# A second score matmul against a residual of Q, with the softmax scale moved into Q, in a transformer layer

### Which function is being tuned?

```python
q1, k1 = (x @ Wq1.T), (x @ Wk1.T)      # 16 heads, rank 4
q2, k2 = (x @ Wq2.T), (x @ Wk2.T)      # 16 heads, rank 8
A1 = einsum('bnhr,bmhr->bhnm', q1, k1)
A2 = einsum('bnhr,bmhr->bhnm', q2, k2)
logits = A1 * A2 * SCALE               # SCALE = 32 ** -0.5, causal mask
x = x + (softmax(logits) @ v) @ Wo.T + bo        # of layernorm(x)
x = x + (silu(n @ wg.T) * (n @ wu.T)) @ wd.T     # n = layernorm(x)
```

### Which lines change?

The scale leaves the exponential and goes into Q33 as its rounding to float32. Its rounding error, C_LO, times Q33 makes a second tile, Q33lo, one for each parity of the head pair; VectorE writes it once for each pair after the chain of DMAs. Each of pass B's score matmuls is followed by a second one with the same K33 block and Q33lo, which adds to the same PSUM region. In the layernorms the variance takes a correction of epsilon; the second layernorm also takes a small correction of the int8 scale, by one ScalarE row operation and four one-row matmuls.

```diff
@@ projections
-            S.op("vector", lambda e, c=c: e.tensor_mul(Q33[c], exsc, pbig2),
+            S.op("vector", lambda e, c=c: e.scalar_tensor_tensor(
+                Q33[c], exsc, S_HI, pbig2, ALU.mult, ALU.mult),
@@ passA_chain
             chain["gather_mark"][c] = ld_c.v
+            lob = c % 2
+            S.op("vector", lambda e, c=c, lob=lob: e.tensor_scalar_mul(
+                Q33lo[lob], Q33[c], C_LO),
+                waits=W((ld_c, chain["gather_mark"][c]),
+                        (s_pe, chain.get("lo_used", [0, 0])[lob])), inc=s_dve)
+            chain.setdefault("lo_ready", {})[c] = s_dve.v
@@ passB_gen, for each of the two heads hh
                             K33[c][base:base + 33, kc * 128:(kc + 1) * 128],
                             Q33[c][base:base + 33, q0 + off:q0 + 512],
-                            start=True, stop=l),
+                            start=True, stop=False),
                             waits=W((ld_c, gather_mark), (ld_k33, k33ones_done),
                                     (s_act, max(stB["exp"][slot], proj_act_done))) if hh == 0 else (),
+                            inc=s_pe)
+                        S.op("tensor", lambda e, c=c, base=base, kc=kc, sreg=sreg, q0=q0, hh=hh,
+                             off=off, l=(not diag): e.matmul(
+                            sreg[:, hh * 512 + off: (hh + 1) * 512],
+                            K33[c][base:base + 33, kc * 128:(kc + 1) * 128],
+                            Q33lo[c % 2][base:base + 33, q0 + off:q0 + 512],
+                            start=False, stop=l),
+                            waits=W((s_dve, chain["lo_ready"][c])) if hh == 0 else (),
                             inc=s_pe)
@@
-                            Pt[slot], sreg, AF.Exp, scale=SCALE),
+                            Pt[slot], sreg, AF.Exp),
@@ emit_ln
-        S.op("vector", lambda e: e.tensor_sub(var, e2, ms), waits=W((s_act, ms_done)), inc=s_dve)
+        eps_lo = float(np.float64(EPS) - np.float64(np.float32(EPS)))
+        S.op("vector", lambda e, b=eps_lo: e.scalar_tensor_tensor(var, e2, b, ms, ALU.add, ALU.subtract),
+             waits=W((s_act, ms_done)), inc=s_dve)
...
+        if rstd_row_lo:
+            qlo = float(np.float64(QSCL) - np.float64(np.float32(QSCL)))
+            S.op("vector", lambda e: e.memset(Mbf[0:1, :], 1.0), inc=s_dve)
+            onesbf_done = s_dve.v
+            S.op("scalar", lambda e, qlo=qlo: e.mul(rrb_sb[0:1, 0:2048], rstd, qlo),
+                 waits=W((s_act, rstd_done)), inc=s_act)
+            rstdlo_done = s_act.v
...
+            if rstd_row_lo:
+                S.op("tensor", lambda e, c0=c0, c1=c1: e.matmul(
+                    pbig2[:, c0:c1], Mbf[0:1, :], rrb_sb[0:1, c0:c1], start=False, stop=True),
+                    waits=W((s_act, rstdlo_done), (s_dve, onesbf_done)), inc=s_pe)
```

More of the change, by code:

```diff
@@ L15 @@
 SCALE = float((R1 * R2) ** -0.5)
+S_HI = float(np.float32(SCALE))
+C_LO = float(np.float32(np.float64(SCALE) / np.float64(S_HI) - 1.0))
 QSCL = float(1.0 / (127.0 * 127.0))
@@ L113, in host_weights @@
     d["ones_row2048"] = np.ones((1, 2048), BF)
+    d["zeros_row2048"] = np.zeros((1, 2048), BF)
     d["onescol_bf"] = np.ones((128, 16), BF)
@@ L133 @@
     ("Eq1", [128, 1024], BF16), ("Ek1", [128, 1024], BF16), ("E2", [128, 1024], BF16),
-    ("ones_row2048", [1, 2048], BF16), ("onescol_bf", [128, 16], BF16),
+    ("ones_row2048", [1, 2048], BF16), ("zeros_row2048", [1, 2048], BF16), ("onescol_bf", [128, 16], BF16),
     ("onesrow_f32", [1, 128], F32), ("onesrow_scaled", [1, 128], F32),
@@ L185, in build @@
     ln2stat = sb("ln2stat", [128, 16384], BF16, CC + 28672)
+    Q33lo = [sb(f"Q33lo_{i}", [128, 2048], BF16, 131584 + i * 4096) for i in range(2)]
     D = 147456
@@ L262, in build, with emit_ln @@
     wv_loaded = ld_wv.v
-    def emit_ln(src_chunks, stat_bf, dst_bf, rstd_row_lhs, first_wait, per_cc_waits=None, psum_gate=0, sqbs=None):
+    def emit_ln(src_chunks, stat_bf, dst_bf, rstd_row_lhs, first_wait, per_cc_waits=None, psum_gate=0, sqbs=None, rstd_row_lo=None):
         sq_mark = {0: 0, 1: 0}
@@ L313, in emit_ln @@
                 waits=W((s_act, ms_done)), inc=s_pe)
-            S.op("tensor", lambda e, c0=c0, c1=c1: e.matmul(
-                pbig2[:, c0:c1], rstd_row_lhs, rstd[:, c0:c1], start=True, stop=True),
+            S.op("tensor", lambda e, c0=c0, c1=c1, l=(not rstd_row_lo): e.matmul(
+                pbig2[:, c0:c1], rstd_row_lhs, rstd[:, c0:c1], start=True, stop=l),
                 waits=W((s_act, rstd_done)), inc=s_pe)
+            if rstd_row_lo:
+                S.op("tensor", lambda e, c0=c0, c1=c1: e.matmul(
+                    pbig2[:, c0:c1], Mbf[0:1, :], rrb_sb[0:1, c0:c1], start=False, stop=True),
+                    waits=W((s_act, rstdlo_done), (s_dve, onesbf_done)), inc=s_pe)
         bc_done = s_pe.v
@@ L485, in build @@
                  "acc_free": [0, 0],
-                 "gather_mark": {}, "mm": 0}
+                 "gather_mark": {}, "mm": 0, "lo_used": [0, 0], "lo_ready": {}}
         def passA_gen(c):
@@ L544, in passA_chain @@
             chain["gather_mark"][c] = ld_c.v
+            lob = c % 2
[4 more added lines that the diff above has]
+            chain.setdefault("lo_ready", {})[c] = s_dve.v
         def passB_gen(c):
             gather_mark = chain["gather_mark"][c]
+            chain.setdefault("lo_used", [0, 0])
             for qc in range(4):
@@ L561, in passB_gen @@
                         S.op("tensor", lambda e, c=c, base=base, kc=kc, sreg=sreg, q0=q0, hh=hh,
-                             off=off, w=w, l=(not diag): e.matmul(
+                             off=off: e.matmul(
                             sreg[:, hh * 512 + off: (hh + 1) * 512],
@@ L594, in passB_gen @@
                                 Pt[slot][:, hh * 512 + off: (hh + 1) * 512],
-                                sreg[:, hh * 512 + off: (hh + 1) * 512], AF.Exp, scale=SCALE),
+                                sreg[:, hh * 512 + off: (hh + 1) * 512], AF.Exp),
                                 waits=W((s_pe, max(smark, ptr))) if hh == 0 else (), inc=s_act)
@@ L611, in passB_gen @@
                 pv_done = s_pe.v
+                chain.setdefault("lo_used", [0, 0])[c % 2] = s_pe.v
                 for hh in range(2):
@@ L732, in build @@
                            per_cc_waits=[(s_dve, mk_) for mk_ in resid_mark],
-                           psum_gate=resid_done, sqbs=[g_s, sq2_sb])
+                           psum_gate=resid_done, sqbs=[g_s, sq2_sb], rstd_row_lo=True)
         if "xn2" in taps:
```

### What did one profiled run look like?

The page is one execution under the profiler, slowest core; times in us unless marked ns, Lnnn a source line. Parts: engine busy times, 40 slices in busy tenths (PEclk is TensorE's granted clock), DMA queues, the critical chain, the costliest instruction groups (busy, mean ns, idle before and its releaser), DMA issues.

```text
span 2136.1 us, 16444 instructions; the slowest of 8 cores (2118.9 to 2136.1 us)
## 1 busy us (share of the span) xinstructions
PE 1520.0 (71%) x5696; PEld 516.1 (24%) x5696; DVE 755.4 (35%) x1343; ACT 570.1 (27%) x684; POOL 43.0 (2%) x82
## 2 busy tenths in 40 slices
PE   1446762268586785859768586667829999999994
PEld 0112220011121221212112121112304444444442
DVE  1342223545354453534535354003461132132131
ACT  1302220024434334444434344441301101100100
POOL 0000000000000000000000000000000101000100
PEclk9667775555555555555555555557959999999997
DMA  7010002000000000000000000004103303303303
GB/s 212 0 15 1 0 0 43 0 1 1 1 1 0 1 1 1 1 1 1 0 1 1 1 1 0 1 0 132 55 0 45 55 1 55 59 6 50 60 0 157
DMA packets 21121, 51.38 MB, mean 24 GB/s; under 512 B 7200, under 2 KB 7202, under 8 KB 17842
## 3 DMA queue, kind: packets, MB, share of 16 engines
q0 software_dynamic: 14704, 23.86, 7.3%
q1 hardware_dynamic: 6338, 26.48, 3.5%
HBM read 65.47 MB, written 8.39 MB: 35 GB/s over the span
## 4 chain that ended last, share of the span: by engine, by line
PE 61%; DVE 17%; ACT 10%; DMA 5%; issue 4%; SPq 1%; DVEq 0%; ACTq 0%; POOL 0%; POOLq 0%
PE pbig L602 9%; PE pbig L779 8%; PE pbig L814 8%; PE pbig L795 8%; PE pbig L498 7%; DVE tscratch L520 7%; PE pbig L562 6%; PE pbig L428 3%; PE pbig L692 3%; PE pbig L572 2%; ACT Pt L588 2%; PE pbig L508 2%; DVE Mpos L524 2%; ACT rb_sb L641 2%; DVE Mpos L516 2%
## 5 line engine op out<-in xcount | busy, mean ns | idle before, releaser
L588 ACT ACTIVATE Pt<-pbig 128x1024 bf16<-128x1024 f32 x224 | 229.2, 1023 | 463.5 <-PE pbig L602 291.0
L602 PE MATMUL pbig<-Pt,V_aug 128*65 128x512 bf16 (+3 forms) x640 | 295.7, 565 | 31.3 <-ACT Pt L588 24.7
L520 DVE TENSOR_REDUCE tscratch<-pbig 128x1 f32<-128x512 f32 (+3 forms) x384 | 225.7, 588 | 196.2 <-PE pbig L498 91.4
L562 PE MATMUL pbig<-Q,K 33*128 33x512 bf16 (+3 forms) x640 | 230.2, 541 | 55.3 <-DMA Q<-Mt 55.3
L498 PE MATMUL pbig<-K,Q 32*128 32x512 bf16 (+3 forms) x640 | 174.1, 532 | 132.6 <-DVE Mpos L524 100.0
L516 DVE TENSOR_REDUCE Mpos<-pbig 128x1 f32<-128x512 f32 (+3 forms) x256 | 152.0, 635 | 213.2 <-PE pbig L508 105.5
L779 PE MATMUL pbig<-xn,wgu 128*128 128x512 bf16 x768 | 175.7, 382 | 37.1 <-DVE xn L325 37.1
L795 PE MATMUL pbig<-xn,wgu 128*128 128x512 bf16 x768 | 173.6, 379 | 0.0
L814 PE MATMUL pbig<-hoct,wdoct 128*128 128x512 bf16 x768 | 166.2, 379 | 5.0 <-DVE hoct L802 5.0
L802 DVE TENSOR_TENSOR hoct<-g_s,pbig 128x1024 bf16<-128x1024 bf16 x48 | 58.6, 1221 | 277.9 <-PE pbig L795 265.8
L787 ACT ACTIVATE g_s<-pbig 128x1024 bf16<-128x1024 f32 x48 | 49.2, 1024 | 389.4 <-PE pbig L779 389.3
(11 more groups left out here) (90 smaller groups left out, 1017.3 us busy)
## 6 DMA issues: line engine op xcount, KB each, us to landing
xf<-xT SPq DMA_DIRECT2D x1, 8192.0 KB, 39.7
xres<-xT SPq DMA_DIRECT2D x8, 1024.0 KB, 4.9
out<-resid SPq DMA_DIRECT2D x8, 1024.0 KB, 10.0
wgu<-wgT POOLq DMA_DIRECT2D x24, 256.0 KB, 4.3
wgu<-wuT POOLq DMA_DIRECT2D x24, 256.0 KB, 4.0
wdoct<-wdT POOLq DMA_DIRECT2D x24, 256.0 KB, 4.8
wvT_sb<-wvT POOLq DMA_DIRECT2D x1, 2048.0 KB, 41.2
woT_sb<-woT POOLq DMA_DIRECT2D x1, 2048.0 KB, 15.1
```

The source lines that it names most:

```text
L520: S.op("vector", lambda e, w=w, hh=hh: e.reduce_max(tscratch[:, hh:hh + 1], A_WINS[hh][:, 0:w], axis=AX), waits=W((s_pe, mm)), inc=s_dve)
L562: off=off, w=w, l=(not diag): e.matmul(sreg[:, hh * 512 + off: (hh + 1) * 512], K33[c][base:base + 33, kc * 128:(kc + 1) * 128], Q33[c][ba ...
L588: S.op("scalar", lambda e, slot=slot, sreg=sreg: e.activation(Pt[slot], sreg, AF.Exp, scale=SCALE), waits=W((s_pe, max(smark, ptr))), inc= ...
L602: f=(kc == 0), l=(kc == nkc - 1): e.matmul(ACC[hh][0:65, off:512], V_aug[:, kc * 1040 + h * 65: kc * 1040 + (h + 1) * 65], Pt[b][:, hh * 5 ...
```

### What were the times without the change?

| | us |
|---|---|
| time, median of 3 runs (2135.93 to 2273.26) | 2156.42 |
| the profiled execution's own time | 2137.62 |
| span of the profiled execution | 2136.1 |
| PE busy (share of the span) | 1520.0 (71%) |
| DVE busy | 755.4 (35%) |
| ACT busy | 570.1 (27%) |
| pass B scores, L562, 640 matmuls, busy | 230.2 |
| pass A scores, L498, 640 matmuls, busy | 174.1 |
| Pt times V, L602, 640 matmuls, busy | 295.7 |
| exponential of a full tile, L588, mean of one | 1.023 |

### What was predicted before the run?

The prediction took TensorE as close to the limit where the change acts, at 0.50 of full clock. Its terms, 233 - 75 + 14 = 172 us on 2137, gave about 2310 us, between 2245 and 2375.

### Did it help?

Slower: a run takes 4.0% more time than it did.

The changed kernel takes 2229.92 us (median of 10 runs, 2227.29 to 2281.45) against 2151.35 us of the kernel before (median of 10 runs, 2135.93 to 2273.26). The ratio is 1.040, with a 95% interval from 1.0361 to 1.0438. The profiled executions span 2225.8 us and 2136.1 us, 89.7 us apart.

What follows compares the result with a forecast made beforehand.

Steps and rivals of the forecast that it cites:

- the price of a step off the diagonal: Pass B's score matmuls off the diagonal: three turns in place of one, 0.86 us more per step, 165 us in all.
- The prediction's other case for this step: Steps off the diagonal: if the second head doesn't overlap at all, another 0.43 us each, ending near 2390 us.
- 68 us of matmuls: Score matmuls on the diagonal: nothing side by side, each doubled, 2 x 1.07 us for 32 blocks, 68 us.
- What the waits absorbed: TensorE's waits for maxima and exponential in the interleaved stretch: 75 us of 86 us taken as filled by added matmuls.
- The small terms: Multiply into Q33lo between DMA chain and pass B, 1.3 us each, 10 us; second layernorm, 4 us.
- The rival: Attention: denser matmuls bring the full clock, halving part of its 1.1 ms, ending near 1900 us; chance of faster 0.05.

### Why the direction was right and the size twice too large

**What made the kernel slower.** Each score matmul of pass B got a second one. With the second matmuls left out and the rest of the change kept, the kernel took 2140.3 us against 2136.2 us before; with them it takes 2229.9 us. They keep TensorE busy 143.0 us longer (1664.6 against 1521.6 us), at a granted clock of 0.50 as before, and about 55 us of that falls into time in which TensorE had been idle. Off the diagonal alone they cost 28.5 us, on the diagonal alone 60.2 us, although the diagonal has only 16 of a head pair's 40 steps.

**The step that failed: the price of a step off the diagonal, "The pair then takes 3 x 0.43 us in place of 0.43: 0.86 us more", 165 us for 192 steps.** The prediction put the second head's first score matmul beside the first head's second one, where the program issues it, so that the four matmuls take three turns. In the trace they take two turns. The two heads' first matmuls start within about 7 ns of each other although the first head's second matmul is issued between them, the two second ones follow together, and the scores take 0.96 us to the next matmul instead of 0.54 us. The added cost is 0.43 us in each of 192 steps, 83 us. Issuing both first matmuls and then both second ones off the diagonal changed nothing (span 2226.7 against 2225.8 us). And a further second matmul for each head, which puts two waiting matmuls between the heads' first ones, again cost 0.43 us and not 0.86 us of TensorE per step. The prediction's other case for this step went the wrong way (no overlap of the heads at all, 2390 us).

The Trainium skill, "TensorEngine Tiling (Array Packing)", section Key Properties, says that different tiles of the array can execute weight loads and matmuls in parallel; the first score matmuls of the two heads, 7 ns apart, agree. The Trainium skill, "TensorE: Matmul & The Clock Gate", section The mechanism, also says that matmuls start and end strictly in program order. Here the trace differs: a matmul issued third starts about 0.39 us before the one issued second, and the measurement decides.

**On the diagonal: predicted 68 us of matmuls, measured 66.0 us busy.** This step of the prediction held. There the mask matmul uses all 128 rows and stands between the heads, in both kernels, and nothing overlaps: a step of full width grew from 1.38 to 2.23 us. That this matmul's place is the reason was shown by moving both masks behind the four score matmuls: the same step took 1.15 us, and the kernel 2156.8 us, 73 us less than the changed kernel with the same work. That it is the 128 rows of the mask matmul, and nothing else about it, is the likeliest reading, but no run separates it.

**What the waits absorbed: predicted 75 us of 86, measured 55 us.** TensorE's waits for the row maxima and for the exponential fell by 54.7 us, and its idle time over the whole span by 54.9 us. The 75 us had been taken for an added 0.86 us per step; at 0.43 us a step fills less of its waits. The kernel with the further second matmul off the diagonal has just that 0.86 us per step: its idle time is 540.3 us against 616.1 us before, 75.8 us less, and its lowest time is 2286.8 us. So the guess fitted the cost that had been predicted, and the cost was what was wrong. The absorbed time lies off the diagonal: 44.7 us were absorbed with the second matmul off the diagonal alone, 4.1 us with it on the diagonal alone. The clearest case is the last head pair, which has no pass A beside it. The changed kernel's steps there, on TensorE's timeline:

```profile
1501.78 0.61 PE L587 MATMUL pbig<-Q,K 33*128 33x512 bf16 x2
1502.18 0.64 PE L596 MATMUL pbig<-Q33lo,K 33*128 33x512 bf16 x2
1503.11 1.03 PE L635 MATMUL pbig<-Pt,V_aug 128*65 128x512 bf16 x2 [0.29 <-ACT Pt L621]
1504.08 0.61 PE L587 MATMUL pbig<-Q,K 33*128 33x512 bf16 x2
```

The same in the kernel before:

```profile
1418.01 0.61 PE L562 MATMUL pbig<-Q,K 33*128 33x512 bf16 x2
1419.35 1.03 PE L602 MATMUL pbig<-Pt,V_aug 128*65 128x512 bf16 x2 [0.73 <-ACT Pt L588]
1420.31 0.61 PE L562 MATMUL pbig<-Q,K 33*128 33x512 bf16 x2
```

Both go round in 2.30 us. The wait for the exponential shrank from 0.73 to 0.29 us and took the second matmuls in whole. The loop is Pt times V and then the exponential behind it: ScalarE's rows there read 1.02 us of exponential and 1.28 us of waiting for Pt times V in both kernels. The second matmuls run beside that exponential.

**The small terms: predicted 14 us, measured about 4 us, at the edge of what can be told.** These were 10 us for the eight multiplies into Q33lo and 4 us in the second layernorm. A multiply took 0.69 us where 1.3 us had been estimated, and only the second score matmuls wait for it.

**The rival: denser matmuls bring attention to the full clock, and the kernel gets faster.** It did not come: from 430 us to near the end of attention the granted clock stayed 0.50, though TensorE's busy share there rose from 73% (710.3 of 970 us) to 80% (840.6 of 1050 us).

**The sum.** With only the failed term mended, 83 + 68 - 75 + 14 gives 90 us, the measured 90 us; that is luck, as too much absorbed and too large small terms cancel. With the measured 55 and 4 us in their place the sum is 100 us. Part of those 10 us is in how idle time is counted. A wait counts as idle only after the end of the matmul before it, some 0.07 us later than the next one starts when nothing is waited for (0.61 us long, 0.54 us from start to start). There are about 100 such waits fewer with the second matmuls off the diagonal alone, which would make 7 us. That is an estimate. It would also explain most of why those matmuls add 74.0 us of busy time and not the 83 us of their starts; the rest stays open.

### What carries over to other kernels?

Matmuls on different rows of the array ran side by side here even when the program put up to two waiting matmuls of one row range between them, so price such a group by the longest queue of one row range, not by the order of issue. A mask matmul over all 128 rows put between them ended that: try gathering such matmuls behind the group, which gave 73 us here. And price added work step by step against the wait in the same step, since the first 0.43 us per step cost 28.5 us here and the next 0.43 us about 57 us.

### What had not been expected of the hardware

- A matmul on rows 64 to 96 started before one or two earlier-issued matmuls on rows 0 to 32 that still waited; the starts of the two heads' matmuls lay about 7 ns apart.
- Placing the 128-row mask behind both heads made a diagonal step with four score matmuls (1.15 us) shorter than one with two score matmuls and a mask behind each (1.38 us).
- As the rows of the kernel before had shown, TensorE kept the granted clock of 0.50 (1.2 GHz) in a stretch of 10 us in which it was busy throughout. The window in the changed kernel (length, busy PE, PEld, DVE, ACT, POOL with counts, clock, DMA share, GB/s):

```profile
915.00:925.00 10.00, 10.00 (x32) 2.00 (x31) 4.82 (x13) 3.07 (x3) 0.00 (x0) 0.50 0.00 1
```
